# A graph network kernel: the first layer's low halves move from the scan into the fused stage, the self loops from GpSimd to VectorE, and the first surplus pass to unit 94

## The diff under test

The low halves are no longer written in pairs 103 to 127 of the scan. In the fused stage, ahead of the one-hot columns of pair j, VectorE writes all low halves that the units due by pair j + 1 read. VectorE, not GpSimd, adds the identity to adjacency tile n, behind the one-hot columns of the pair that lies 3 after the tile's last. The first surplus pass stands behind unit 94 instead of 49 on TensorE and ScalarE, and the first tile sums, which read its outcome, move from unit 108 to 136.

```diff
-SPILL_AT = [END[0], START[TILES] + 170, START[2 * TILES] + 170]
-OVER_AT = [SPILL_AT[0] + 45, SPILL_AT[1] + 60, SPILL_AT[2] + 60]
+SPILL_AT = [END[0] + 45, START[TILES] + 170, START[2 * TILES] + 170]
+OVER_AT = [SPILL_AT[0] + 28, SPILL_AT[1] + 60, SPILL_AT[2] + 60]
...
+            def add_loops(n):
+                dve.wait_ge(evac, PER_TILE * (n + 1))
+                a = tiles16[n % ASLOTS][:, n, :]
+                dve.tensor_tensor(a, a, ident16[:], ALU.add).then_inc(looped, 1)
...
-                if j >= LOW_AT:
-                    n = -(-TILES // (SCAN - LOW_AT))
-                    for t in range((j - LOW_AT) * n, min((j - LOW_AT + 1) * n, TILES)):
-                        low_first(t)
                 dve.wait_ge(settled, SETTLED_OF[j])
                 one_hots(j)
-            j = SCAN
+            j, lows, loops = SCAN, 0, 0
             while j < NPAIR:
+                while lows < min(DUE[min(j + 1, NPAIR - 1)], TILES):
+                    low_first(lows)
+                    lows += 1
                 one_hots(j)
+                if j == TILE_PAIR[loops + 1] + SKEW:
+                    add_loops(loops)
+                    loops += 1
                 if j >= LAG:
                     upto(DUE[j - LAG])
                 j += 1
+            while loops < TD:
+                add_loops(loops)
+                loops += 1
             upto(UNITS + 300)
...
-            def add_loops(n):
-                pool.wait_ge(evac, PER_TILE * (n + 1))
-                a = tiles16[n % ASLOTS][:, n, :]
-                pool.tensor_tensor(a, a, ident16[:], ALU.add).then_inc(looped, 1)
-
             pool.wait_ge(tab_out, 16)
             spill(-1)
-            add_loops(0)
             pool.wait_ge(rows_out[0], 16 * GROUPS)
             pool.wait_ge(stored_0, 16)
             spill(0)
-            n_looped = 1
             for g in range(SSTEPS):
-                while n_looped < TD and START[DENSE_Q[n_looped]] <= (STEP_UNIT[g - GR] + 40 if g >= GR else START[DENSE_Q[1]]):
-                    add_loops(n_looped)
-                    n_looped += 1
                 fetch_row(g)
-            while n_looped < TD:
-                add_loops(n_looped)
-                n_looped += 1
```

## The program it belongs to

```python
def _gcn_conv(x, W, b, src, dst, norm, num_nodes):
    h = x @ W
    msg = h[src] * norm[:, None]          # norm = dinv[src] * dinv[dst], self loops included
    agg = jax.ops.segment_sum(msg, dst, num_segments=num_nodes)
    return agg + b
...
    h = relu(_gcn_conv(_layernorm(x), W1, b1, ...)); h = relu(_gcn_conv(h, W2, b2, ...))
    x = x + _gcn_conv(h, W3, b3, ...)
    x = x + ffn(_layernorm(x)[None], ...)[0]
```

## Where the time went without the edit

| what | us |
|---|---|
| time, median of 3 runs | 2284.11 (2282.21 to 2286.22) |
| the profiled execution's own time / its span | 2287.69 / 2285.9 |
| TensorE busy | 2048.4 |
| VectorE busy | 1171.6 |
| GpSimd busy | 1052.1 |
| TensorE idle until a self loop of GpSimd (L881 <- L1368) | 11.5 |
| zero fill of `extra`, 6272 KB, from issue to landing, median of 2 | 31.6 |
| store of rows, 896 KB, from issue to landing, median of 7 | 4.1 |
| store of an adjacency tile, 1568 KB, in 180 to 340 us, median of 4 | 6.3 |

### Its profile

How to read it: one execution, slowest core, us unless ns; L and a number is a source line. 1 busy time by engine, 2 the same in 40 slices (tenths; PEclk the granted TensorE clock), 3 DMA queues, 4 the chain that set the end, 5 groups by cost and what they waited for, 6 DMA issues and landing times. The chain is left out here.

```text
span 2285.9 us, 31969 instructions
## 1 busy us (share of the span) xinstructions
PE 2048.4 (90%) x10669; PEld 1161.4 (51%) x10669; DVE 1171.6 (51%) x4855; ACT 569.6 (25%) x1214; POOL 1052.1 (46%) x1194
## 2 busy tenths in 40 slices
PE   7854689999999999899999999899898995999998
PEld 6642345665555555344444444344433442666776
DVE  5798899999888774132322230255544445211111
ACT  5804133334444542021111111000001011121111
POOL 4400314555666662357777772377777760000000
PEclk8955899999999999999999999999999997999999
DMA  7334724455556556457677665577767754000000
GB/s 248 82 115 149 271 94 159 142 181 173 193 190 196 194 195 248 167 196 236 226 246 235 226 232 179 187 243 245 243 231 263 244 150 165 17 16 16 16 16 32
DMA packets 165661, 391.79 MB, mean 171 GB/s; under 512 B 27890, under 2 KB 118184, under 8 KB 153224
## 3 DMA queue, kind: packets, MB, share of 16 engines
q1 hardware_dynamic: 109720, 249.31, 31.2%
q0 software_dynamic: 49504, 134.16, 19.5%
q10 hardware_dynamic: 6288, 6.42, 0.8%
HBM read 286.62 MB, written 103.17 MB: 171 GB/s over the span
## 5 line engine op out<-in xcount | busy, mean ns | idle before, releaser
L1362 POOL DMA_INDIRECT space_rows<-row_dram,src_s x990 | 952.4, 962 | 383.6 <-issue 213.6
L881 PE MATMUL ag<-space_a,space_ring 128*128 128x512 f16 x2107 | 631.3, 382 | 11.7 <-POOL space_ring L1368 11.5
L657 DVE TENSOR_SCALAR space_tables<-iota,space_tables 128x148 f16<-128x148 f16 (+2 forms) x1958 | 414.4, 271 | 0.1
L892 PE MATMUL ag<-space_rows,hots 128*128 128x512 f16 x990 | 378.2, 382 | 26.7 <-DMA space_rows<-row_dram,src_s 22.7
L854 PE MATMUL pw<-space_tables 128*128 128x147 f16 (+2 forms) x1958 | 318.5, 249 | 72.9 <-DVE space_tables L657 61.6
L854 PEld LDWEIGHTS pw<-space_tables 128*128 128x128 f16 x1958 | 203.5, 116 | 273.1 <-DVE space_tables L657 120.2
L1120 ACT ACTIVATE space_ring<-pw 128x784 f16<-128x784 f32 (+1 forms) x241 | 207.2, 860 | 339.1 <-PE pw L854 330.3
L881 PEld LDWEIGHTS ag<-space_a,space_ring 128*128 128x128 f16 x2107 | 200.2, 98 | 118.6 <-POOL space_ring L1368 11.7
L653 DVE TENSOR_TENSOR space_tables<-iota_many,space_tables 128x512 f16<-128x512 f16 x490 | 203.6, 415 | 29.6 <-PE pw L854 27.7
L881 PE MATMUL pw<-space_b,space_ring 128*128 128x512 f16 x784 | 205.0, 382 | 5.8 <-DVE space_work L681 5.8
L696 DVE TENSOR_SCALAR hots<-iota,key_s 128x128 f16<-128x128 f16 x990 | 207.4, 270 | 1.6
(11 more groups left out here) (318 smaller groups left out, 1910.6 us busy)
## 6 DMA issues: line engine op xcount, KB each, us to landing
space_ring<-adj SPq DMA_DIRECT2D x48, 1568.0 KB, 7.6
adj<-space_ring SPq DMA_DIRECT2D x32, 1568.0 KB, 6.1
space_tables<-adj SPq DMA_DIRECT2D x16, 1568.0 KB
space_work<-extra SPq DMA_DIRECT2D x147, 128.0 KB
space_rows<-row_dram,src_s POOLq DMA_INDIRECT x990
extra<-hots SPq DMA_DIRECT2D x2, 6272.0 KB, 31.6
space_b<-in_x_turned SPq DMA_DIRECT2D x7, 896.0 KB, 13.6
space_a<-in_x SPq DMA_DIRECT2D x7, 896.0 KB, 5.3
```

Of the source, the lines that this page charges most:

```text
L657: ins = dve.tensor_scalar(ohi[:, r, i, 0:n], iota16[:, 0:n], key[:, 2 * j + i:2 * j + i + 1], None, ALU.is_equal)
L881: mm = pe.matmul(bank(q), a[:, k, :], hh[l][:, k, :], start=i == 0, stop=i == TILES - 1)
L892: pe.matmul(bank(q), hots_area[:, g % HOTS, :], slots[g % GR], start=False, stop=i == n).then_inc(g_used, 1)
L1362: pool.indirect_dma_start(slots[g % GR], None, row_dram[g // SSTEPS], bass.IndirectOffsetOnAxis(src_s[:, s:s + 1], 0)).then_inc(g_in[g % G ...
```

## Timing with the edit

Run time went up by 0.94%.

| kernel | median us | lowest to highest | runs |
|---|---|---|---|
| before | 2283.32 | 2282.21 to 2286.99 | 8 |
| changed | 2305.48 | 2302.30 to 2308.33 | 7 |

The ratio is 1.0094, with a 95% interval of 1.0082 to 1.0105: the change makes the kernel about 22 us slower. The profiled execution took 2301.66 us with a span of 2299.9 us, against 2287.69 and 2285.9 us before. So the two traces hold 14.0 of the 22 us. When the changed kernel was measured and profiled a second time, its span was 2305.7 us.

What follows compares the result with a forecast made beforehand. Where the change acts, VectorE was taken to set the pace (busy 36.00 of 36.00 us from 226 to 262 us). The terms -11.3 + 1 + 9 + 4 + 3 = about +5 us gave 2289 us, range 2278 to 2299 us.

Steps and rivals of the forecast that it cites:

- VectorE's relief in the scan comes back in full before pair 211: Pairs 140 to 211: low halves return almost whole on VectorE, so pair 211 comes at about 263 us against 262, +1.
- TensorE's wait for the self loop queued behind the pass is gone: From 262 to 274 us: TensorE no longer waits for a self loop behind GpSimd's surplus pass, -11.3 us.
- TensorE waits for the first surplus pass at unit 94: TensorE reaches unit 94 at 286 us, the 29 us pass has its rows at 295 us; wait of some 9 us.
- Tile 3's eviction waits for an adjacency store: Near 302 us: the first adjacency store, queued behind the zero fills, lands near 305 us; TensorE waits some 4 us more.
- The 32 self loops cost VectorE about 0.15 us each: Self loops moved to VectorE add about 0.15 us each, some 3 us while VectorE sets the pace.

Runs made afterwards that it cites:

- both edits: Changed kernel with the zero fills issued ahead of the row stores and VectorE waiting after pair 222 for GpSimd's first copy; 2281.52 us, ratio 0.9978.

## Looking back

### Why the prediction was right in direction and wrong in size

The main cause of the loss: the 49 low halves became the last thing that the row stores, and behind them the first surplus pass and the zero fills, wait for, and they now end about 38 us later (the last row store, which waits for the last low half, is issued at 257.5 us instead of 218.9), in a stretch that leaves no slack. With the low halves alone put back into the scan the kernel took 2281.61 us, a ratio to before of 0.9976, where the changed kernel has 1.0094 in one measurement and 1.0076 in another. The direction was forecast for this reason. The forecast was +5 us (2289 us, at most 2299; its terms add to 5.7), the measurement +22 us. The steps of the forecast one by one:

- **VectorE's relief in the scan comes back in full before pair 211, near the end of adjacency tile 1, +1 us.** Right in kind, 5 us off in size. The last eviction of the first tile came 21 us earlier, as forecast (205.1 us instead of 226.3). The last full one of tile 1 still came 4.1 us earlier, so the low halves took back 17 of the 21 us.
- **TensorE's wait for the self loop queued behind the pass is gone, -11.3 us.** Right. This wait of 11.3 us is not in the changed kernel. With the 4.1 us above it would make a lead of 15.4 us just ahead of the pass, and the evictions show 14.0.
- **TensorE waits for the first surplus pass at unit 94, +9 us.** This is the step that failed: it waited 25.4 us. The duration of the pass, 29 us from its start to the gathered rows, was taken over from the kernel before, and the pass took 46.6 us (261.70 us to TensorE's start at 308.3). From 262 us on, GpSimd's first instruction, a copy of one value per partition, stood for 22.58 us beside VectorE's unbroken run of one-hots and ended 0.05 us after VectorE stopped. When VectorE was made to pause for 0.21 us near 266 us, the same copy ended there, and TensorE's wait was 10.4 us, close to the forecast 9. The kernel then took 2292.43 us (ratio 1.0025).
- **Tile 3's eviction waits for an adjacency store that lands near 305 us behind the zero fills, +4 us.** Right as a mechanism, and hidden in the changed kernel, since the longer wait at unit 94 covered it. With the pause of VectorE added it came out: the eviction waited 9.26 us, until 305.59 us. With the zero fills issued ahead of the row stores, and the copy not held, TensorE waited 1.1 us at unit 94, the eviction not at all, and the kernel took 2281.52 us (0.9978).
- **The 32 self loops cost VectorE about 0.15 us each, some 3 us.** The price of one is right: VectorE's next instruction started 0.14 us behind the start of the self loop, at the median. The effect is not isolated. The changed kernel's lag grew by 3.3 us from the 33rd eviction to the end of the fused stage, but all of it by the 121st (604 us), when 16 of the 32 self loops had run. From 311 to 606 us VectorE also stood still ahead of ten of its 13 self loops until ScalarE had evicted the tile, for 7.9 us in total, and the sums of the finished tiles, begun later, are packed closer. What each of these costs no run separates.

In sum: -14.0 us up to the pass, +26.1 us at it (forecast 9 + 4), +3.6 us behind it, which makes +15.7 us at the end of the fused stage, and +14.0 us at the end of the trace. The other 8 of the 22 us of the medians lie outside these two executions: of the kernel before, the profiled one (2287.69 us) is slower than all timed runs, and of the changed one it is the fastest (2301.66 us). In the second profile of the changed kernel the fused stage ends 18.3 us late, and the span is 19.8 us longer than that before. Where those further microseconds arise was not isolated.

The Trainium skill (SBUF — State Buffer, "Who interferes with whom") says that a VectorE instruction with two SBUF inputs contends with a GpSimd instruction that reads SBUF for a pair of ports that the two engines share, and that the one that comes later is blocked until the other is done. The trace agrees in kind: the copy stood beside VectorE's run, part of which is a comparison of two SBUF inputs (128x512), and ended with it. When the copy was made early, a memset, which reads nothing, passed in 0.40 us at the same place, and the cast behind it stood for 21.80 us. It differs in length: the wait lasted not one VectorE instruction of 0.2 to 0.4 us but more than 100 of them, to the end of the run. That the shared ports are the reason is not shown by these runs. They show that it is VectorE's run and not the DMA traffic: with the traffic at 140 GB/s instead of 347 the copy still took 22.68 us.

### What to carry to other kernels

Before moving work later because a later engine slot is as good, follow what is queued behind its last piece, in program order on the DMA queue too: here 49 small instructions took 6 MB of stores, 13 MB of zero fills and a whole surplus pass with them. A duration taken from one place in the schedule holds only beside the same neighbour; a chain of small GpSimd instructions placed where VectorE never pauses can stand for as long as VectorE runs. A fill that depends on nothing should be issued ahead of stores that wait for something: that alone was worth 5.5 to 10 us here.

### What the runs showed of the hardware

- A GpSimd instruction of one value per partition (a copy, in one kernel a cast) stood for 21.80 to 22.68 us in four profiles beside VectorE instructions that followed each other without a pause, and ended 0.05 to 0.06 us after the first pause each time. In a fifth, where the pause was made on purpose, it stood for 3.28 us and ended 0.04 us after VectorE's stop, at 265.76 us. In three kernels the same copy took 0.18 to 0.50 us in the middle of a run as dense (at 226.99 us in the kernel before, at 262.12 us with both edits, at 224.53 us with the low halves back). What decides whether it gets in was not found. The point of VectorE's cycle at which it starts doesn't tell by itself: with both edits it began 0.57 us after the start of VectorE's 128x512 comparison and was let in, and with the zero fills alone issued early it began 0.59 us after the same instruction and was held.
- From 226 to 262 us, with low halves between the one-hots and 127 matmuls instead of 192, TensorE was granted 0.55 of full speed, near the lower level of 1.2 GHz, where before it had 0.92. No cost of it shows there, since VectorE set the pace (36.00 of 36.00 us busy).
